# A normalisation on another engine, expert numbers read four at a time, and a new order of the steps, in a two-layer attention and expert kernel

## The chip, the cores and the metric

One core of a Trainium2 chip. The metric is the device time of one execution in microseconds. The core has a tensor engine (PE in the profile), a vector engine (DVE), a scalar engine (ACT), GpSimd (POOL) and SyncE (SP), which issues transfers and does no arithmetic. Each engine runs its own instructions strictly in the order in which they were written for it; engines wait for each other through semaphores.

## The reference, cut to what matters

```python
# x: (16, 256, 128); 16 batches of 256 tokens of 128 numbers
x = _layernorm(x + _L0_attn_ref(x, w_q, w_k, w_v, w_o))
x = _layernorm(x + _L0_ffn_ref(x, ...))

def _L0_attn_ref(x, w_q, w_k, w_v, w_o):     # 16 query heads, 4 key heads of 8 numbers
    q, k, v = heads(x @ w_q), heads(x @ w_k), heads(x @ w_v)
    q, k = rope(rms_norm(q)), rope(rms_norm(k))
    scores = tanh(q k^T / sqrt(8) / 50) * 50          # causal mask
    return softmax(scores) v @ w_o

def _L0_ffn_ref(x, ...):
    hn = _layernorm(x, ln1_g, ln1_b)                  # 16 heads of 8, no mask
    x = x + softmax((hn @ wq + bq)(hn @ wk + bk)^T / sqrt(8)) (hn @ wv + bv) @ wo + bo
    hn2 = _layernorm(x, ln2_g, ln2_b)
    idx = argmax(hn2 @ gate_w + gate_b)               # one of 8 experts for each token
    mid = relu(hn2 @ w1[idx] + b1[idx])               # 128 -> 512
    return x + mid @ w2[idx] + b2[idx]                # 512 -> 128
```

## The kernel before

The work is cut into named steps. A step's name begins with a letter for its stage: `a` projects and rotates queries and keys of a batch, `b` makes the scores of the first attention and its exponentials, `c` its output, residual and moments; `d` and `e` do the same for the second attention, with the row maxima (`d_mx` on PE, `d_max` on DVE, line L1379) ahead of the exponentials; `f` finishes a batch: output, residual, second normalisation, choice of the expert, and the row that each token gets. `n` is the batch, 0 to 15.

The experts work on slots. A slot is a tile of at most 128 tokens that chose the same expert. The step `f_scatter` writes each batch's normalised rows, 264 numbers each, to a table in device memory (`routed_rows`), sorted by expert, and `p_plan` works out four times (after batches 7, 11, 14 and 15) which slots can run: for each the expert's number and the first row, kept as integers in a tile `slots`. There are 39 slots; the last plan, after batch 15, has slots 23 to 38, and `JOINED` is 23. For a slot `s`, SP loads its rows (`g_row`, L700 and L701) and the expert's first weights (`g_w`, L706 and L707); PE transposes the rows (`g_hT`, L1010), ACT scales them (`g_hTc`, L1151), PE multiplies up (`g_up`, L1025) and down (`g_down`, L1037) with ACT's relu between (`g_mid`); DVE adds the residual and takes the moments (`g_z`), POOL the inverse root (`g_rs`, L1686), DVE normalises (`g_y`, L1545), and POOL stores the rows to the output by their token numbers (`g_out`, L1691). Buffers of `t_row` turn over every eight slots, so `g_row(s)` waits for the store of slot `s - 8`.

A transfer's address that is known only at run time takes a register: SP loads it from the tile `slots` (a load, a bounds calculation, an assertion) ahead of each transfer. PE and ACT load the expert's number in the same way, once for each slot.

The second normalisation of a batch: DVE takes mean and variance (`f_mo`, L1294 and L1298) into the tile `mv3`, which has one buffer; POOL adds epsilon and takes the inverse root (`f_pow`, L1659 and L1661) into `rl3`; DVE subtracts the mean and multiplies (`f_ln`, L1314) into the tile `row`; POOL adds the residual half of the row (`f_res`) and scatters it (`f_scatter`, L1680). `c_pow` and `c_x1` (L1643, L1653) are the same normalisation for the first layer, with the negated mean as a tile of its own, on POOL.

What sets the order is a table, `ORDER`: for each step name a rank for each batch or slot. All steps are sorted by rank, and each engine is given its own steps in that order. Among the steps are fillers (`w_fill`, L754 and L757): matmuls of a constant tile into a bank that nobody reads yet; the table says where they stand on PE. Results of PE go to rings of banks (`ring_s`, `ring_p`, two banks each), taken in the order of the table.

Of the kernel before, what the change touches and what calls it, by code (L numbers as in the profile page):

```python
# [109 lines left out]
def wait_turn(eng, sem, n, buffers, each):  # L110
# [11 lines left out]
JOINED = PLANS[LAST][1]  # L122
TILE_SHAPE = dict(c_pv="columns", f_pv="columns")
# [6 lines left out]
    "a_add": (41, 100, 212, 289, 393, 551, 669, 780, 906, 1045, 1168, 1294, 1436, 1534, 1721, 1831),  # L130
    "a_kT": (127, 174, 268, 397, 514, 643, 717, 861, 971, 1126, 1256, 1397, 1551, 1629, 1778, 1914),
    "a_kTc": (129, 176, 272, 399, 516, 646, 721, 865, 974, 1138, 1258, 1403, 1553, 1633, 1780, 1921),
    "a_load": (0, 38, 37, 35, 40, 242, 487, 612, 691, 877, 1007, 1115, 1243, 1360, 1547, 1590),
    "a_pow": (198, 283, 403, 529, 645, 772, 892, 1043, 1173, 1278, 1433, 1540, 1719, 1828),
    "a_qT": (126, 167, 263, 369, 489, 588, 708, 829, 954, 1105, 1235, 1374, 1524, 1613, 1762, 1884),
    "a_qTc": (128, 170, 266, 373, 499, 603, 712, 842, 958, 1112, 1241, 1377, 1529, 1622, 1767, 1896),
    "a_qkv": (33, 96, 188, 271, 375, 496, 621, 756, 875, 999, 1135, 1264, 1401, 1507, 1661, 1791),
    "a_red": (39, 101, 196, 278, 391, 517, 638, 764, 885, 1040, 1151, 1276, 1428, 1517, 1696, 1805),
    "a_root": (42, 130),
    "a_rope": (36, 99, 209, 282, 383, 508, 641, 770, 889, 1013, 1154, 1280, 1422, 1521, 1679, 1809),  # L140
    "a_split": (81, 138, 245, 320, 427, 561, 677, 799, 934, 1083, 1201, 1340, 1499, 1572, 1742, 1854),
    "a_sq": (34, 97, 193, 275, 379, 498, 626, 760, 883, 1006, 1149, 1270, 1414, 1512, 1672, 1794),
    "a_stack": (98, 147, 254, 334, 433, 570, 686, 815, 943, 1091, 1209, 1349, 1509, 1588, 1751, 1872),
    "a_xT": (23, 79, 152, 241, 299, 420, 538, 745, 802, 908, 1097, 1191, 1337, 1440, 1606, 1720),
    "a_xTc": (24, 82, 172, 246, 336, 452, 565, 753, 810, 917, 1100, 1228, 1348, 1467, 1620, 1743),
# [22 lines left out]
    "c_mo": (236, 333, 419, 593, 694, 824, 942, 1072, 1227, 1362, 1510, 1599, 1732, 1899, 2041, 2169),  # L168
    "c_o": (215, 294, 401, 528, 660, 796, 895, 1026, 1188, 1304, 1442, 1536, 1692, 1817, 2005, 2116),
    "c_oT": (222, 300, 406, 534, 676, 800, 910, 1031, 1212, 1323, 1462, 1562, 1700, 1832, 2012, 2121),  # L170
    "c_oTc": (224, 302, 408, 539, 680, 809, 913, 1055, 1214, 1325, 1466, 1569, 1705, 1837, 2017, 2124),
    "c_ob": (211, 291, 392, 515, 657, 792, 891, 1020, 1186, 1298, 1435, 1530, 1687, 1811, 1997, 2112),
    "c_pow": (247, 358, 444, 601, 705, 833, 957, 1102, 1232, 1378, 1532, 1640, 1768, 1904, 2047, 2171),
# [1549 lines left out]
```

## Time and profile before

| | |
|---|---|
| median of three timed runs | 567.4 us (565.55, 567.4, 571.3) |
| the profiled execution | 562.17 us, of which its span is 560.4 us |
| instructions in the trace | 15315 |
| mean granted PE clock over the span | 0.974 of full |
| busy share: PE, DVE, ACT, POOL | 88%, 79%, 72%, 59% |

The span runs from the first instruction of the program to the last. PE's busy time includes the fillers, and its matmuls overlap in the pipeline, so a busy PE need not be at its peak. The first 26 us load weights and start batch 0; from about 30 to 500 us batches overlap, three or four stages at a time, with slots of the first plans between them; after 500 us only slots run.

### The profile page before, as it was taken

To read this page: it belongs to the slowest core of one execution; us is meant where nothing else is said; L and a number is where in the kernel's file an instruction comes from. 1 tells how busy PE (TensorE), PEld (TensorE's weight loads), DVE (VectorE), ACT (ScalarE), POOL (GpSimd) and SP (SyncE) were. 2 spreads that over 40 slices of the span, in tenths; PEclk is the share of its full clock that TensorE was granted. 3 is DMA by queue.
4 is the path that set the end of the run, shared out by engine and by line. 5 is a ranking of instruction groups with operands and counts; after the bars stand their busy time and mean duration, and the time that the engine had idled before them with its cause. 6 is when DMAs were issued, how large, how long until landed. Compare 5 with 4: busy or idle time off the path is not lost.

```text
span 560.4 us, 15315 instructions
## 1 busy us (share of the span) xinstructions
PE 493.4 (88%) x5313; PEld 302.6 (54%) x5313; DVE 444.1 (79%) x1185; ACT 405.2 (72%) x566; POOL 329.0 (59%) x617
## 2 busy tenths in 40 slices
PE   3988799898999899999998999998999998988981
PEld 2754444445445454546444556565655565677881
DVE  0737968998898799898987999999999887674542
ACT  1297858887997888979897899796887373635650
POOL 4257643547666454764764757747765264375654
PEclk9999889999999899999998999999999999999986
DMA  5802000000100000100113320000133059367540
GB/s 133 257 2 79 11 2 1 12 1 19 46 2 30 2 11 3 39 13 11 40 33 95 90 85 21 17 7 6 41 110 94 7 172 320 114 192 195 148 126 13
DMA packets 32915, 36.44 MB, mean 65 GB/s; under 512 B 8338, under 2 KB 24888, under 8 KB 32712
## 3 DMA queue, kind: packets, MB, share of 16 engines
q1 hardware_dynamic: 28796, 27.71, 17.2%
q0 software_dynamic: 2784, 6.43, 3.3%
q10 hardware_dynamic: 1260, 1.32, 0.8%
q8 instruction: 44, 0.72, 0.6%
q14 instruction: 31, 0.25, 0.2%
HBM read 22.51 MB, written 13.23 MB: 64 GB/s over the span
## 4 chain that ended last, share of the span: by engine, by line
PE 39%; DVE 24%; issue 11%; ACT 11%; DMA 6%; POOL 5%; SPq 3%; POOLq 0%; DVEq 0%; ACTq 0%
DVE mx L1379 9%; PE out L933 8%; ACT p L1075 4%; PE ring_s L919 4%; PE ring_s L901 3%; PE out L818 3%; ACT p L1129 3%; ACT p L1081 3%; PE ring_p L757 2%; PE ring_p L1037 2%; DMA qs<-mT 2%; PE ring_p L872 2%; PE ring_s L805 2%; PE ring_p L770 1%; DMA t_row<-routed_rows 1%
## 5 line engine op out<-in xcount | busy, mean ns | idle before, releaser
L1379 DVE TENSOR_REDUCE mx<-ring_s 128x4 f32<-128x1024 f32 x128 | 153.9, 1218 | 16.8 <-PE ring_s L901 15.4
L1129 ACT ACTIVATE p<-ring_s 128x1024 f32<-128x1024 f32 x128 | 126.9, 1031 | 26.1 <-PE ring_s L919 25.3
L1620 POOL TENSOR_SCALAR_AFFINE_SELECT p<-p 128x512 f32<-128x512 f32 (+1 forms) x96 | 75.2, 797 | 61.8 <-ACT p L1081 61.3
L1075 ACT ACTIVATE p<-ring_s 128x1024 f32<-128x1024 f32 x96 | 97.0, 1028 | 14.1 <-PE ring_s L805 13.6
L1081 ACT ACTIVATE p<-p 128x2048 f32<-128x2048 f32 x64 | 94.5, 1489 | 0.3
L933 PE MATMUL out<-p,v 128*32 128x256 f32 x1024 | 69.7, 396 | 1.6 <-DVE rb L1441 0.9
L901 PE MATMUL ring_s<-kc,qs 32*128 32x256 f16 x512 | 48.2, 278 | 8.8 <-DVE mx L1379 3.7
L1691 POOL DMA_INDIRECT out<-t_y,t_row x39 | 40.4, 1035 | 26.2 <-DVE t_y L1545 17.1
L1624 POOL TENSOR_SCALAR stack<-stack 128x256 f16<-128x256 f16 (+2 forms) x80 | 29.2, 386 | 40.0 <-DVE stack L1256 22.5
L919 PE MATMUL ring_s<-qs,kc 32*128 32x256 f16 x512 | 45.4, 272 | 5.8 <-DMA qs<-mT 2.2
L1037 PE MATMUL ring_p<-w_down,t_midT 128*128 x312 | 45.0, 289 | 0.0
L933 PEld LDWEIGHTS out<-p,v 128*32 128x32 f32 x1024 | 28.5, 112 | 26.1 <-issue 12.7
L818 PE MATMUL out<-p,v 128*32 128x256 f32 x512 | 41.0, 393 | 0.5 <-DVE r L1305 0.2
L1680 POOL DMA_INDIRECT routed_rows<-row,pos x32 | 33.0, 1032 | 13.7 <-issue 8.0
L805 PE MATMUL ring_s<-qs,kT 32*128 32x512 f16 x192 | 36.2, 386 | 4.9 <-ACT p L1075 2.3
L1037 PEld LDWEIGHTS ring_p<-w_down,t_midT 128*128 128x128 f32 x312 | 38.8, 195 | 0.8
L757 PE MATMUL ring_p<-blank 128*128 128x256 f16 x204 | 29.4, 287 | 9.3 <-DMA w_qkv<-in_L_attn_w_v 9.3
L1686 POOL TENSOR_TENSOR t_rs<-t_ve,small 128x1 f32<-128x1 f32 x39 | 22.4, 580 | 25.8 <-DVE t_ve L1538 25.3
L901 PEld LDWEIGHTS ring_s<-kc,qs 32*128 32x128 f16 x512 | 14.7, 93 | 37.5 <-DVE mx L1379 15.0
L1151 ACT ACTIVATE t_hT<-ring_p,ln_cols 128x128 f32<-128x128 f32 x39 | 17.9, 459 | 18.8 <-PE ring_p L1010 18.8
L919 PEld LDWEIGHTS ring_s<-qs,kc 32*128 32x128 f16 x512 | 14.5, 92 | 28.6 <-ACT p L1129 8.0
L872 PE MATMUL ring_p<-w_qkv,hnT 128*128 128x384 f32 x64 | 28.4, 535 | 0.9 <-DVE out_parts L1345 0.5
(210 smaller groups left out, 1029.6 us busy)
## 6 DMA issues: line engine op xcount, KB each, us to landing
w_up<-in_L_ffn_w SPq DMA_DIRECT2D x39, 256.0 KB, 2.9
routed_rows<-padrow SPq DMA_DIRECT2D x8, 660.0 KB
t_row<-routed_rows SPq DMA_DIRECT2D x39, 132.0 KB, 2.4
xs<-in_L_attn_x SPq DMA_DIRECT2D x16, 128.0 KB, 2.2
pick_bits<-in_c_pick SPq DMA_DIRECT2D x1, 1024.0 KB, 6.5
routed_rows<-padrow SPq DMA_DIRECT2D x7, 132.0 KB, 2.1
out<-t_y,t_row POOLq DMA_INDIRECT x39, 2.8
routed_rows<-row,pos POOLq DMA_INDIRECT x32
```

The source lines that it names most:

```text
L757: nc.tensor.matmul(spare[:, 0:256], blank[:, 0:P], blank[:, 0:256], start=True, stop=True)
L805: mm = nc.tensor.matmul(bank(f"b_sc{u}", n)[:, j * 512:(j + 1) * 512], kT1[32 * i:32 * i + 32, n % 2, keys * P:(keys + 1) * P], rows, star ...
L818: nc.tensor.matmul(out1[32 * c:32 * c + 32, half * S:(half + 1) * S], v1[:, n % 2, 0, i, v, :], p1[:, 3 * half + g, j * 512 + v * S:j * 51 ...
L901: mm = nc.tensor.matmul(bank(f"d_mx{j}", n)[:, z * 512 + g * S:z * 512 + (g + 1) * S], qs2[32 * i:32 * i + 32, n % 2, 2 * k + g, t * P:(t ...
L919: mm = nc.tensor.matmul(bank(f"e_sc{u}", n)[:, j * 512 + v * S:j * 512 + (v + 1) * S], kc2[32 * i:32 * i + 32, n % 2, g, keys * P:(keys + ...
L933: mm = nc.tensor.matmul(out2[32 * c:32 * c + 32, half * S:(half + 1) * S], v2[:, n % 2, keys, 8 * half + 2 * c + v, :], p2[:, u, at:at + S ...
L1037: mm = nc.tensor.matmul(bank("g_down", s)[:, 0:D], t_midT[:, s % 2, c * P:(c + 1) * P], w_down[:, bass.ds(e * FF + c * P, D)], start=False ...
L1075: nc.scalar.activation(p1[:, u], bank(f"b_sc{u}", n)[:], ACT.Tanh, scale=float(ISQ / CAP)).then_inc(b_s.sem, 1)
L1081: nc.scalar.activation(at, at, ACT.Exp, scale=CAP).then_inc(b_x.sem, 1)
L1129: nc.scalar.activation(p2[:, u], bank(f"e_sc{u}", n)[:], ACT.Exp, scale=float(ISQ)).then_inc(e_s.sem, 1)
L1379: nc.vector.tensor_reduce(mx2[:, t, 2 * pair:2 * pair + 2, 2 * k:2 * k + 2], bank(f"d_mx{j}", n)[:].rearrange("p (z g s) -> p z g s", z=2, ...
L1620: nc.gpsimd.affine_select(out=w, in_=w, compare_op=ALU.is_ge, fill=0.0, base=0, pattern=[[0, w.shape[1]], [1, P]], channel_multiplier=-1). ...
```

## The change

Four things change.

`f_ln` moves from DVE to POOL: two instructions for each batch, as addition of a negated mean and multiplication. `f_pow` gets one more instruction, which negates the mean into a new tile `minus3`. Its semaphore is now POOL's (`row_p`), and `f_mo(n)` on DVE waits for it.

For slots from 23 on, SP, PE and ACT read four entries of `slots` with one load, without the bounds calculation and the assertion, and keep them in registers.

`ORDER` is written anew: every step keeps its name and number of instances, but nearly all ranks differ.

There are 191 fillers where there were 209.

```diff
+FOUR = 4
 ORDER = {
...
-    "a_xT": (23, 79, 152, 241, 299, 420, 538, 745, 802, 908, 1097, 1191, 1337, 1440, 1606, 1720),
...
+        minus3 = sb("minus3", [P, T])
...
-        row_v = steps("row_v", "row")
...
-        f_p = steps("f_p", "ve rstd sum id")
+        f_p = steps("f_p", "ve minus rstd sum id")
+        row_p = steps("row_p", "row")
...
+        def load_slots(engine, which, s, top):
+
+            s -= (s - JOINED) % FOUR
+            _, values = nc.values_load_multi_w_load_instructions(
+                slots[0:1, which, s:s + FOUR], engines=[engine], min_val=0, max_val=top,
+                skip_runtime_bounds_check_because="the plan clamps the expert, and sums of tile counts bound the row")
+            return dict(zip(range(s, s + FOUR), values))
...
-                at = sp.value_load(slots[0:1, 1, s:s + 1], min_val=0, max_val=ROWS - P)
+                if s < JOINED:
+                    at = sp.value_load(slots[0:1, 1, s:s + 1], min_val=0, max_val=ROWS - P)
+                else:
+                    if s not in row_of:
+                        row_of.update(load_slots(mybir.EngineType.SP, 1, s, ROWS - P))
+                    at = row_of.pop(s)
...
-                e = sp.value_load(slots[0:1, 0, s:s + 1], min_val=0, max_val=E - 1)
+                if s < JOINED:
+                    e = sp.value_load(slots[0:1, 0, s:s + 1], min_val=0, max_val=E - 1)
+                else:
+                    if s not in up_of:
+                        up_of.update(load_slots(mybir.EngineType.SP, 0, s, E - 1))
+                    e = up_of.pop(s)
...
-                if s >= JOINED:
-                    expert_of[s] = pe.value_load(slots[0:1, 0, s:s + 1], min_val=0, max_val=E - 1)
+                if s >= JOINED and s not in expert_of:
+                    expert_of.update(load_slots(mybir.EngineType.PE, 0, s, E - 1))
...
-                wait(dve, row_v, n - 1, "row")
+                wait(dve, row_p, n - 1, "row")
                 moments(r2[:, n % 2], st3, mv3, n, f_v)
-
-            def f_ln(n):
-                dve.wait_ge(f_p.sem, f_p.upto(n, "rstd"))
-                if n >= 2:
-                    wait_turn(dve, rows_out[n % 2], n - 2, 2, 16 * T)
-                norm(lambda t: row[:, n % 2, t, 0:D], r2[:, n % 2], mv3, rl3).then_inc(row_v.sem, 1)
...
+                nc.gpsimd.tensor_scalar(minus3[:], mv3[:, :, 0], -1.0, 0.0, ALU.mult, ALU.add).then_inc(f_p.sem, 1)
                 pool.wait_ge(f_p.sem, f_p.upto(n, "ve"))
                 nc.gpsimd.tensor_tensor(rl3[:], ve3[:], half[:, 0:T], ALU.pow).then_inc(f_p.sem, 1)
+
+            def f_ln(n):
+                pool.wait_ge(f_p.sem, f_p.upto(n, "rstd"))
+                if n >= 2:
+                    wait_turn(pool, rows_out[n % 2], n - 2, 2, 16 * T)
+                for t in range(T):
+                    last = nc.gpsimd.tensor_scalar(row[:, n % 2, t, 0:D], r2[:, n % 2, t, :], minus3[:, t:t + 1], rl3[:, t:t + 1],
+                                                   ALU.add, ALU.mult)
+                last.then_inc(row_p.sem, 1)
```

PE at the start of the program, before. `ring_p<-blank` are fillers, `ident,xs` transposes a batch of x, `w_qkv,xT` projects it, `identh,stack` transposes the rotated queries of batch 0:

```order
L757 MATMUL ring_p<-blank 128x256 x22
L763 MATMUL ring_p<-ident,xs 128x128 x2
L757 MATMUL ring_p<-blank 128x256 x8
L770 MATMUL ring_p<-w_qkv,xT 128x192 x2
L757 MATMUL ring_p<-blank 128x256 x36
L763 MATMUL ring_p<-ident,xs 128x128 x2
L757 MATMUL ring_p<-blank 128x256 x13
L770 MATMUL ring_p<-w_qkv,xT 128x192 x2
L757 MATMUL ring_p<-blank 128x256 x24
L781 MATMUL ring_p<-identh,stack 128x128 x8
```

PE at the same place, after (line numbers are larger by 21):

```order
L778 MATMUL ring_p<-blank 128x256
L784 MATMUL ring_p<-ident,xs 128x128 x2
L778 MATMUL ring_p<-blank 128x256 x6
L791 MATMUL ring_p<-w_qkv,xT 128x192 x2
L778 MATMUL ring_p<-blank 128x256 x5
L784 MATMUL ring_p<-ident,xs 128x128 x2
L778 MATMUL ring_p<-blank 128x256 x11
L791 MATMUL ring_p<-w_qkv,xT 128x192 x2
L778 MATMUL ring_p<-blank 128x256 x4
L784 MATMUL ring_p<-ident,xs 128x128 x2
L778 MATMUL ring_p<-blank 128x256
L802 MATMUL ring_p<-identh,stack 128x128 x8
```

The fillers ahead of the transposed queries fall from 103 to 28, and a third batch's transpose comes ahead of them.

SP in the last plan, before; ISA stands for the bounds calculation, the assertion and the address:

```order
L706 TENSOR_LOAD slots
L706 ISA x2
L707 ISA
L707 DMA w_up<-in_L_ffn_w 128x512
L700 TENSOR_LOAD slots
L700 ISA x2
L701 ISA
L701 DMA t_row<-routed_rows 128x264
```

SP in the last plan, after, where a second load of four has just been made (L614 is in the helper, L728 loads weights, L717 rows):

```order
L614 TENSOR_LOAD slots
L717 ISA
L717 DMA t_row<-routed_rows 128x264
L728 ISA
L728 DMA w_up<-in_L_ffn_w 128x512
L717 ISA
L717 DMA t_row<-routed_rows 128x264
L728 ISA
L728 DMA w_up<-in_L_ffn_w 128x512
```

One load stands for four, and two of the three small instructions ahead of each transfer are gone.

POOL at the end of batch 15, before: the inverse root, the residual half of the row, two output stores, and the scatter:

```order
L1659 TENSOR_SCALAR ve<-mv 128x2
L1661 TENSOR_TENSOR rl<-ve,small 128x2
L1667 TENSOR_TENSOR row<-x,r 128x2x128
L1670 TENSOR_SCALAR row<-small 128x2
L1691 DMA out<-t_y,t_row 4096x128 x2
L1680 DMA routed_rows<-row,pos 34688x264 x2
```

POOL at the same place, after:

```order
L1668 TENSOR_SCALAR ve<-mv 128x2
L1669 TENSOR_SCALAR minus<-mv 128x2
L1671 TENSOR_TENSOR rl<-ve,small 128x2
L1705 TENSOR_TENSOR t_rs<-t_ve,small 128x1
L1710 DMA out<-t_y,t_row 4096x128
L1686 TENSOR_TENSOR row<-x,r 128x2x128
L1689 TENSOR_SCALAR row<-small 128x2
L1678 TENSOR_SCALAR row<-r,minus,rl 128x128 x2
L1710 DMA out<-t_y,t_row 4096x128
L1699 DMA routed_rows<-row,pos 34688x264 x2
```

The normalisation L1678 now stands in POOL's queue, behind a store and the residual, and ahead of the scatter.

## Rows read from the trace of the kernel before

**Rows 1.** Page, busy time, share of the span and instructions of each engine.

```profile
PE 493.4 (88%) x5313; PEld 302.6 (54%) x5313; DVE 444.1 (79%) x1185; ACT 405.2 (72%) x566; POOL 329.0 (59%) x617
```

**Rows 2.** Busy us by stretch: PE, PEld, DVE, ACT, POOL, then clock, DMA.

```profile
98.00:434.00 336.00, 311.34 (x3585) 174.24 (x3585) 305.98 (x760) 283.59 (x353) 213.66 (x418) 0.98 0.12 35
504.00:546.00 42.00, 37.49 (x293) 34.70 (x292) 19.47 (x80) 24.87 (x77) 25.69 (x32) 0.96 0.57 158
532.00:546.00 14.00, 12.08 (x90) 11.59 (x90) 5.59 (x25) 7.67 (x25) 7.79 (x10) 0.88 0.46 128
```

**Rows 3.** Timeline, TensorE, first 40 us: start, length, engine, line, operation.

```profile
9.28 4.08 PE L757 MATMUL ring_p<-blank 128*128 128x256 f16 x22 [9.28 <-DMA w_qkv<-in_L_attn_w_v]
13.19 0.38 PE L763 MATMUL ring_p<-ident,xs 128*128 128x128 f32 x2
14.28 0.82 PE L770 MATMUL ring_p<-w_qkv,xT 128*128 128x192 f32 x4
14.94 4.09 PE L757 MATMUL ring_p<-blank 128*128 128x256 f16 x36
23.77 0.61 PE L781 MATMUL ring_p<-identh,stack 128*128 128x128 f16 x8
```

**Rows 4.** Timeline, VectorE, GpSimd and ScalarE, first 40 us.

```profile
15.71 0.29 DVE L1206 COPY v<-ring_p 128x128 f32<-128x128 f32 x1 [5.31 <-ACT sq L1069]
...
21.75 1.18 POOL L1624 TENSOR_SCALAR stack<-stack 128x256 f16<-128x256 f16 x4 [3.88 <-DVE stack L1256]
...
25.89 4.69 ACT L1075 ACTIVATE p<-ring_s 128x1024 f32<-128x1024 f32 x5 [4.09 <-PE ring_s L805]
```

**Rows 5.** Groups by line: busy us, mean ns of one, idle before.

```profile
L1314 DVE TENSOR_SCALAR row<-r,mv,rl 128x128 f32<-128x128 f32 x32 | 12.2, 428 | 0.6 <-POOL rl L1661 0.6
...
L1653 POOL TENSOR_SCALAR x<-r,minus,rl 128x128 f32<-128x128 f32 x32 | 15.2, 478 | 0.2
L1643 POOL TENSOR_SCALAR minus<-mv 128x2 f32<-128x2 f32 x16 | 3.2, 201 | 0.3
```

**Rows 6.** Single lines: duration in ns, least, median and most.

```profile
L1314 DVE TENSOR_SCALAR row<-r,mv,rl x32: 334/342/1124, 110.6 to 494.7; 128x128 f32<-128x128 f32 x32
...
L1653 POOL TENSOR_SCALAR x<-r,minus,rl x32: 437/446/957, 62.6 to 472.0; 128x128 f32<-128x128 f32 x32
```

**Rows 7.** Chain of waits, VectorE's normalisation on it: first and last of five.

```profile
207.39 0.91 DVE row L1314 x2
...
494.48 0.59 DVE row L1314 x2
```

**Rows 8.** Busy time by stretch, around two falls of the clock (columns as before).

```profile
60.00:80.00 20.00, 17.26 (x157) 8.04 (x154) 16.10 (x28) 11.26 (x17) 9.80 (x18) 0.83 0.03 8
186.00:196.00 10.00, 8.29 (x89) 3.73 (x89) 7.68 (x22) 7.64 (x10) 3.73 (x10) 0.83 0.00 1
```

**Rows 9.** Chain of waits in the tail: SyncE's queue, two issues in a row.

```profile
506.48 0.28 SPq L706
506.80 0.15 SPq L706
507.22 0.33 SPq L707
507.74 0.27 SPq L700
```

**Rows 10.** SyncE's register load, one line: ns, least, median and most.

```profile
L700 SPq TENSOR_LOAD <-slots x39: 262/273/932, 295.0 to 539.2; - x39
```

**Rows 11.** Chain of waits in the tail: the transfers on it.

```profile
513.24 2.70 DMA t_row<-routed_rows
525.29 3.96 DMA out<-t_y,t_row
```

**Rows 12.** GpSimd's output stores, one line: ns, then us to landing.

```profile
L1691 POOL DMA_INDIRECT out<-t_y,t_row x39: 966/1034/1120, 348.9 to 553.3; - x39
DMA to landing us min/median/max: 2.1/2.8/4.4
```

More of the change, by code:

```diff
@@ L135 @@
[L135 to L140, printed above, removed]
@@ L168 @@
[L168 to L172, printed above, removed]
@@ L296 @@
[L296 to L309 removed]
[9 rows of a table removed]
+    "a_add": (31, 48, 147, 233, 339, 496, 614, 722, 840, 1010, 1176, 1270, 1412, 1506, 1678, 1825),
@@ new lines @@
+    "a_kT": (55, 103, 171, 319, 438, 555, 672, 781, 916, 1074, 1206, 1353, 1504, 1599, 1737, 1881),
+    "a_kTc": (56, 108, 177, 320, 441, 565, 675, 787, 922, 1076, 1211, 1369, 1505, 1604, 1740, 1882),
+    "a_load": (217, 2, 15, 33, 166, 288, 446, 558, 660, 777, 969, 1120, 1193, 1322, 1460, 1569),
+    "a_pow": (126, 225, 326, 488, 613, 731, 836, 997, 1178, 1298, 1451, 1517, 1708, 1831),
+    "a_qT": (52, 98, 170, 307, 414, 519, 651, 769, 912, 1065, 1196, 1333, 1487, 1561, 1736, 1851),
+    "a_qTc": (54, 99, 172, 318, 421, 539, 663, 772, 921, 1071, 1202, 1336, 1494, 1574, 1739, 1871),
@@ new lines @@
+    "a_qkv": (11, 36, 105, 187, 294, 423, 561, 685, 809, 941, 1084, 1222, 1363, 1474, 1627, 1759),
+    "a_red": (20, 50, 123, 201, 315, 451, 575, 712, 829, 966, 1106, 1253, 1407, 1495, 1680, 1778),
+    "a_root": (40, 63),
+    "a_rope": (22, 46, 124, 202, 312, 435, 584, 705, 835, 972, 1110, 1241, 1397, 1493, 1642, 1775),
+    "a_split": (42, 89, 150, 240, 350, 497, 616, 744, 879, 1032, 1183, 1314, 1480, 1534, 1710, 1836),
+    "a_sq": (17, 44, 113, 193, 299, 434, 563, 689, 816, 954, 1093, 1229, 1380, 1481, 1636, 1760),
@@ new lines @@
+    "a_stack": (47, 91, 158, 269, 374, 505, 635, 763, 896, 1042, 1195, 1316, 1486, 1554, 1713, 1839),
+    "a_xT": (3, 19, 45, 117, 276, 348, 461, 609, 730, 858, 990, 1153, 1258, 1409, 1579, 1683),
+    "a_xTc": (10, 21, 51, 122, 286, 380, 491, 610, 735, 898, 1016, 1157, 1267, 1413, 1592, 1690),
[22 rows of a table added]
+    "c_mo": (159, 251, 358, 482, 637, 758, 881, 1028, 1205, 1331, 1489, 1558, 1727, 1862, 2030, 2107),
+    "c_o": (132, 211, 296, 463, 598, 729, 845, 976, 1137, 1265, 1398, 1502, 1661, 1799, 1981, 2080),
@@ new lines @@
+    "c_sum": (125, 196, 287, 442, 580, 711, 827, 960, 1107, 1259, 1390, 1483, 1644, 1784, 1970, 2069),
+    "c_x1": (221, 341, 425, 506, 706, 891, 1023, 1169, 1339, 1484, 1585, 1687, 1883, 1951, 2137, 2312),
+    "c_y": (148, 243, 316, 476, 628, 747, 864, 1008, 1159, 1303, 1434, 1532, 1679, 1835, 1993, 2095),
+    "d_b0": (180, 282, 405, 547, 669, 788, 928, 1066, 1215, 1351, 1522, 1616, 1749, 1896, 2051, 2150),
+    "d_b1": (183, 291, 413, 549, 686, 800, 940, 1080, 1220, 1356, 1523, 1617, 1765, 1904, 2053, 2162),
@@ new lines @@
+    "d_hi": (185, 301, 420, 573, 697, 808, 943, 1083, 1223, 1359, 1529, 1637, 1767, 1906, 2057, 2164),
+    "d_kT": (203, 331, 453, 588, 716, 847, 979, 1115, 1248, 1403, 1546, 1674, 1788, 1947, 2068, 2194),
+    "d_kTc": (207, 336, 460, 595, 724, 853, 982, 1122, 1251, 1405, 1553, 1688, 1794, 1955, 2075, 2197),
+    "d_lo": (191, 310, 424, 574, 700, 810, 949, 1090, 1228, 1364, 1533, 1657, 1771, 1923, 2058, 2169),
+    "d_m": (297, 409, 540, 679, 823, 948, 1064, 1210, 1334, 1478, 1665, 1811, 1929, 2039, 2156, 2262),
@@ new lines @@
+    "p_bT": (208,),
+    "p_bTc": (227,),
+    "p_bias": (153,),
+    "p_fold0": (84,),
+    "p_fold1": (129,),
+    "p_fold2": (137,),
+    "p_fold3": (149,),
+    "p_folds0": (90,),
+    "p_folds1": (136,),
+    "p_gain": (43,),
+    "p_parts": (323,),
+    "p_plan": (1392, 1959, 2300, 2381),
+    "p_rows": (852,),
+    "p_scale": (121,),
+    "p_turn": (141,),
+    "q_pad0": (2195,),
+    "q_pad1": (2205,),
+    "q_pad2": (2220,),
+    "q_pad3": (2221,),
+    "q_pad4": (2230,),
+    "q_pad5": (2258,),
@@ L319 @@
+    "q_pad6": (2274,),
+    "q_pad7": (2284,),
+        "w_fill": (1, 4, 5, 6, 7, 8, 9, 12, 13, 14, 16, 18, 23, 24, 25, 26, 27, 28, 29, 30, 32, 34, 35, 37, 38, 39,
[8 rows of a table added]
 }
@@ L657, in _ @@
         def _(sp):
+            row_of, up_of = {}, {}
             def load_x(n):
@@ L1152, in g_hTc @@
                                      bias=ln_cols[:, 3:4]).then_inc(hT_s.sem, 1)
-                if s >= JOINED:
-                    expert_of[s] = act.value_load(slots[0:1, 0, s:s + 1], min_val=0, max_val=E - 1)
+                if s >= JOINED and s not in expert_of:
+                    expert_of.update(load_slots(mybir.EngineType.Activation, 0, s, E - 1))
             def g_mid(s):
@@ L1310, in c_mo @@
                 moments(r1[:, n % 2], st1, mv1[:, n % 2], n, c_v)
-            def norm(dst, src, mv, rl):
-                for t in range(T):
-                    last = nc.vector.tensor_scalar(dst(t), src[:, t, :], mv[:, t, 0:1], rl[:, t:t + 1],
-                                                   ALU.subtract, ALU.mult)
-                return last
             def p_folds(n, j):
@@ L1677, in f_scatter @@
                 pool.wait_ge(f_p.sem, f_p.upto(n, "id"))
-                pool.wait_ge(row_v.sem, row_v.upto(n, "row"))
+                pool.wait_ge(row_p.sem, row_p.upto(n, "row"))
                 for t in range(T):
```

176 lines of the change are left out of this document (68 added, 108 removed), and 141 rows, old and new, of the table ORDER.

## The prediction

> **What bounds the kernel now.** I read the page first: TensorE (PE) is busy 88% of the span, VectorE (DVE) 79%, GpSimd (POOL) 59% [rows 1]. Then the stretches, because the shares hide three stages. From 98 to 434 us the batches run in steady state: PE is busy 311 and DVE 306 of 336 us, so two engines are nearly full at once, 25 and 30 us of idle time are all there is, and POOL with 214 us has room [rows 2]. In the tail, where only the experts' slots are left, no compute engine is full: in the 42 us from 504 PE idles 4.5 us and DVE is busy less than half [rows 2]. The chain of waits says why: there it runs along SyncE's (SP's) own queue, register load after register load, with a transfer now and then [rows 9, 11]. At the start, the timeline of PE shows filler matmuls standing in front of real ones [rows 3].
>
> The profiled execution took 562.2 us, 560.4 of it the span. The three timed runs have their median at 567.4, 5.2 more. I make the sum on the profiled execution and take the same microseconds off the median.
>
> **The start: fewer fillers ahead of the first batch.** Before batch 0's query transpose (L781) PE has 22 + 8 + 36 + 13 + 24 = 103 fillers, afterwards 28. The first transpose of x waits for 22 of them: they begin at 9.28, it begins at 13.19 [rows 3]. One filler takes 4.08/22 = 0.185 us while the clock is low and 4.09/36 = 0.114 us later [rows 3]. In the new order one filler (0.19), the transpose at low clock (twice 0.38), six fillers (1.1) and the projection at low clock (twice 0.82) follow from 9.28: it ends at 13.0 instead of 15.10, 2.1 us earlier, or 2.9 to 3 if the clock rises on the way. From there to the transposed queries the path is DVE's rotation and square root, from 15.71, then POOL's stacking, 21.75 to 22.93 [rows 4], whose lengths do not hang on PE. Then L781 started 0.84 us late, at 23.77, behind the last fillers [rows 3]; only one stands there now. That is 2.9 to 3.8 us. Against it, PE has little to do in the 5 us before, so the transposes and the first scores may run at the low clock: 1.2 us at most (0.61 for L781 and about as much for what follows it). I take **2.5 us**, ends 1.7 and 3.8. ScalarE's first long run, from 25.89 [rows 4], moves with it.
>
> **The normalisation of the expert rows moves from DVE to POOL.** DVE loses 32 instructions, 12.2 us busy [rows 5]. It does not lose 12.2 us of path: on the chain of waits L1314 stands five times with 3.7 us in all [rows 7]. POOL gains 32 x 0.478 (L1653 is the same operation on the same shape there) and 16 small negations x 0.201 [rows 5]: 15.3 + 3.2 = 18.5 us, which its idle time covers, and each negation delays the inverse root behind it by 0.2 us; on the chain that is perhaps three times, 0.6. The path loses 3.7 - 0.6, so **3 us**. The ends: 12.2, if all of DVE's time is worth its length, since DVE is nearly full, and 0, if PE is as late as DVE was. What is late next in steady state is PE in any case.
> Here a rule speaks against the change. An operation on either engine is sometimes held up: L1314 takes 334 ns at least and 1124 at most on DVE, L1653 437 to 957 on POOL [rows 6]. If each of the 32 new POOL passes held DVE for its 0.478 us, DVE would be given back 12.2 us and charged 15.3; at the chain's share (3.7/12.2 = 0.3) the term turns from -3 into +1. That is a rival below. The Trainium skill, page "Perfetto Trace Analysis", section "Optimizing Scalar/DVE Operations", has the rule: the two engines share an SBUF port, so moving work between them might not help. The spread of rows 6 agrees with a shared resource but does not show who held it.
>
> **The new order and its fillers.** All steps stand in another order; the table of ranks is new throughout. What can be priced is the fillers: 209 before, 191 now, and outside the start 106 before, 163 now, mostly one or two at a time between two steps. 57 x 0.114 = 6.5 us if PE never has a gap there; it has 25 us of gaps. In return the clock may fall less often: around 70 us the granted clock averages 0.83 over 20 us, which is 6.8 us at 1.2 GHz, around 190 (and alike at 250 and 300) 0.83 over 10 us, 3.4 us each, always after PE had idled [rows 8]. 17 us at half speed cost at most 8.5. I take **0**, ends +6.5 and -8.5.
>
> **The tail: one register load for four slots.** Each of SP's issues in the tail repeats every 1.2 us: a load (0.28), a bounds calculation (0.15), an address, the transfer's issue (0.33) and small steps between [rows 9]. Load and bounds, with what lies between, take 0.6 of it, from 506.48 to about 507.06. The 32 issues of the last plan's 16 slots take 32 x 1.2 = 38 us; now 32 x 0.6 = 19, and eight loads of four words, each between 0.27 (one load's median [rows 10]) and four times that, 2 to 9 us. I take the lower price, since what is repeated in a single load is its start. Either way SP stops being the bound: 21 to 28 us for 16 slots, or 1.3 to 1.8 each, where it took 2.4; PE's 293 matmuls from 504 on [rows 2] are 16.3 slots of 18, at 2.3 us busy each. So the exact price decides nothing, and what is late next is PE.
> The Trainium skill, page "DMA: Bandwidth & Descriptors", section "Latency and other measured facts", gives a register load a floor of about 600 ns, amortised by loading four at a time. This trace has 0.27 us, so by the page eight loads would be an estimated 4.8 us, within those ends.
> What can be won is PE's idle time in the tail, 4.5 us, and the low clock from 532 on (0.88 over 14 us, so 3.4 us at half speed, 1.7 lost) that follows a wait for rows [rows 2]: 6.2 us. Two things eat of it. A row load must wait until the store of eight slots earlier has landed: one such landing, 3.96 us, is already on the chain [rows 11], and stores take 1.03 us of POOL each and land 2.8 us later [rows 12]. And in the last batch POOL now normalises (2 x 0.478) ahead of its scatter, which delays the first rows of the last plan by 1 us. I take **4 us**, ends 6.2 and 0. The same batching on PE and ScalarE saves sequencer time that lies beside other work: nothing.
>
> **Sum.** 2.5 + 3 + 0 + 4 = 9.5 us: 552.7 for an execution like the profiled one, and 567.4 - 9.5 = **558 us** for the median, 1.7% faster.
>
> **Rivals.**
> *The fillers lie on the path.* PE is as full as DVE, and every filler that meets no gap costs 0.114 us: 558 + 6.5 = 564.4. For it: 93% busy PE. Against it: each stands where the order expects a wait.
> *The two engines hold each other up,* as priced above: +1 for -3, 562.
> *The stores hold the tail.* If row loads wait for landed stores as long as they waited for SP, the batching does not show: +4, 562.
> *The new wait makes it slower.* DVE's moments of batch n now wait for POOL's normalisation of batch n-1, because the mean and variance have one buffer. Before, that was DVE's own earlier instruction. Behind the waiting instruction stands all of DVE's queue, above all the row maxima, for which PE waits in turn. POOL's queue is in order too: ahead of the normalisation may stand a mask, a store or a root. In the order it is tight for batches 1, 6 and 14. The price is 15 waits x the delay; at 0.63 us each it eats the 9.5 us, and with one POOL pair (0.96) and part of a mask, 1.5 us, it is 22.5: 567.4 - 9.5 + 22.5 = 580. Against it: POOL is free 36% of the steady state.
>
> **How the numbers follow.** My forecast, with the cases still faster than it, gets 0.60; the fillers 0.12, the shared resource 0.08, the stores 0.07; the new wait 0.13. About 1% (5.7 us) is what a measurement of this kernel can tell from no change. The three middle rivals come out within it, so the chances are 0.60 faster, 0.27 within 1%, 0.13 slower. For the range I let the forecast's own terms reach halfway to their good ends (3.2 + 7.6 + 4.3 + 5.1 = 20 us, 547, rounded to 546) and the other way past the fillers' case with a lost tail (564.4 + 4), to 570; beyond that lies most of the slower rival. 546 to 570.
>
> **What would show it.** Right: ScalarE's first run (L1075 before) starts 2 to 4 us earlier; DVE's busy time falls by about 12 and POOL's rises by 18; SP's issues in the tail come 0.6 us apart and the chain there runs along PE or the stores; PE idles under 2 us in the 40 us before its last matmul. Wrong: idle time on DVE ahead of the moments ended by POOL's row write; a PE busier by 6 us in steady state with no shorter stage; more falls of the clock than five between start and end. The prediction as a whole fails if the steady state, 336 of 560 us, moves by more than 10 us either way by its new order, which no row of this trace can price.

## The result, and the profile after

The changed kernel takes 549.5 us in the median (545.71 to 550.07, four runs) where before takes 566.5 (565.4 to 571.3): a ratio of 0.967 [0.961, 0.973]. Ratios, here and below, are taken over all runs but the few slow ones, so they differ a little from the ratio of the medians (0.970 here). The forecast was 558, 1.7% faster; the gain is 3.3%. Direction and range hold, the size is about half of what came. The profiled execution took 550.07 us, of which the span is 548.3.

The page of after, busy time, which answers to [rows 1]:

```profile
PE 488.7 (89%) x5301; PEld 302.8 (55%) x5301; DVE 433.9 (79%) x1153; ACT 404.6 (74%) x566; POOL 346.7 (63%) x665
```

DVE has lost 10.2 us and POOL has gained 17.7, close to the forecast (12 and 18). The stretches of after say where the time went; columns as in [rows 2], from and to, length, busy time of PE, PEld, DVE, ACT and POOL, granted clock, DMA share and GB/s:

```profile
72.50:194.30 121.80, 117.95 (x1385) 63.27 (x1384) 110.21 (x252) 110.02 (x133) 80.50 (x173) 1.00 0.05 13
98.00:434.00 336.00, 320.97 (x3768) 186.39 (x3767) 305.47 (x754) 286.07 (x361) 230.90 (x463) 1.00 0.13 37
504.00:534.00 30.00, 26.51 (x215) 24.16 (x215) 14.74 (x62) 17.95 (x59) 18.55 (x25) 1.00 0.50 142
```

The first row runs from the row maxima of batch 0 to those of batch 5 (step `d_nm`, L1401). The same stretch of before (L1386 to L1386), same view:

```profile
73.20:205.90 132.70, 119.74 (x1388) 62.29 (x1387) 114.42 (x261) 112.24 (x135) 78.03 (x164) 0.98 0.04 12
```

The stretch is 10.9 us shorter. PE idles 132.70 - 119.74 = 13.0 us before and 3.9 after. But PE's busy time counts fillers, and the new order has more of them here, 20 before and 47 + 8 after. The same stretches, for the line of most fillers alone (L757 before, L778 after):

```profile
73.20:205.90 132.70, 3.39 (x20) 1.55 (x20) 0.98 0.04 12
72.50:194.30 121.80, 10.72 (x47) 3.63 (x47) 1.00 0.05 13
```

Where a filler overlaps other matmuls it fills no gap. With the fillers taken out, PE idles 15.7 us before and 8.7 after, so the new order closes 7.0 us of gaps. The other 3.9 us are busy time that is gone from the stretch: 38 matmuls that the new order has outside it, and a fall of the clock (0.98 against 1.00).

In the wider row, from 98 to 434 us, PE does 3768 matmuls, fillers included, instead of 3585 [rows 2]. In the row from 504 on PE still idles 3.5 of 30 us.

From batch 5 on the two kernels drift apart slowly. Step by step, after is ahead of before by 0.7 us at the maxima of batch 0, 11.6 at batch 5, 15.5 at batch 12, 11.9 at the last scatter and 12.1 at the end. So in this execution the start gave next to nothing, five batches gave 11 us, and the tail held what there was. Why some 4 us are lost again ahead of the last scatter was not tried.

The start of after, TensorE's timeline (start, length, operation, and in brackets the wait and what ended it), which answers to [rows 3]:

```profile
9.40 0.63 PE L784 MATMUL ring_p<-ident,xs 128*128 128x128 f32 x2
...
18.22 0.69 PE L784 MATMUL ring_p<-ident,xs 128*128 128x128 f32 x2 [4.60 <-DMA xs<-in_L_attn_x]
18.70 2.55 PE L778 MATMUL ring_p<-blank 128*128 128x256 f16 x11
...
24.37 0.61 PE L802 MATMUL ring_p<-identh,stack 128*128 128x128 f16 x8
```

Batch 0 starts 3.8 us earlier (9.40 against 13.19). But the transpose of batch 1 stands ahead of the queries of batch 0 in PE's queue, and PE waits 4.6 us for its x. The eleven fillers behind it take 0.23 us each, and the granted clock is 0.50 from 18.70 to 21.25. (In `after_again`, below, they take as long while the clock is recorded as 1.00, so that record does not tell of every slow pace in the start.) The transposed queries come at 24.37, later than the 23.77 of before.

The register loads of after: the four-word load on SyncE, ScalarE and PE (ns, least, median, most), beside [rows 10]:

```profile
L614 SPq TENSOR_LOAD <-slots x8: 862/893/1107, 485.9 to 518.7; - x8
L614 ACTq TENSOR_LOAD <-slots x4: 912/1025/1119, 494.5 to 523.3; - x4
L614 PEldq TENSOR_LOAD <-slots x4: 997/1002/1017, 495.0 to 525.3; - x4
```

SyncE's issues stand 0.58 us apart, as forecast (timeline of its queue in after):

```profile
504.04 0.33 SPq L717 DMA_DIRECT2D t_row<-routed_rows  x1
504.62 0.33 SPq L728 DMA_DIRECT2D w_up<-in_L_ffn_w  x1
```

The chain of waits in after's tail no longer runs along SyncE ([rows 9]) but, from 502 to 522 us, along a ring of three steps on two engines:

```profile
502.68 0.97 POOL out L1710
503.66 0.59 POOL t_rs L1705
504.28 0.36 DVE t_y L1554
504.69 0.74 issue
505.44 1.03 POOL out L1710
506.50 0.59 POOL t_rs L1705
507.12 0.36 DVE t_y L1554
507.52 0.73 issue
508.25 1.03 POOL out L1710
```

POOL's inverse root, DVE's normalisation and POOL's store follow each other, 2.8 us for each slot, because the next root stands behind the store in POOL's queue. My sum had named PE as the next bound; my signs allowed for the stores, not for the root.

### The profile page after: what moved, and what is told of

Read it like the earlier page. It is cut to its first block and busy times, and to the rows that moved or that the text cites. A ratio compares the mean times of both kernels' runs of the same rounds, so it can differ in the third digit from the quotient of the medians.

```text
span 548.3 us, 15131 instructions
## 1 busy us (share of the span) xinstructions
PE 488.7 (89%) x5301; PEld 302.8 (55%) x5301; DVE 433.9 (79%) x1153; ACT 404.6 (74%) x566; POOL 346.7 (63%) x665
## 3 DMA queue, kind: packets, MB, share of 16 engines
q1 hardware_dynamic: 28796, 27.71, 17.7%
## 5 line engine op out<-in xcount | busy, mean ns | idle before, releaser
L954 PE MATMUL out<-p,v 128*32 128x256 f32 x1024 | 67.2, 388 | 0.2 <-DVE rb L1450 0.2
L778 PE MATMUL ring_p<-blank 128*128 128x256 f16 x184 | 40.5, 303 | 10.0 <-DMA w_qkv<-in_L_attn_w_v 9.2
L839 PE MATMUL out<-p,v 128*32 128x256 f32 x512 | 41.3, 394 | 1.3 <-POOL p L1629 0.7
L922 PEld LDWEIGHTS ring_s<-kc,qs 32*128 32x128 f16 x512 | 14.8, 92 | 31.2 <-issue 12.2
L778 PEld LDWEIGHTS ring_p<-blank 128*128 128x128 f16 x184 | 17.4, 108 | 25.8 <-issue 11.1
L940 PEld LDWEIGHTS ring_s<-qs,kc 32*128 32x128 f16 x512 | 16.2, 93 | 23.3 <-issue 6.2
```

Source lines behind the costliest of these rows:

```text
L778: nc.tensor.matmul(spare[:, 0:256], blank[:, 0:P], blank[:, 0:256], start=True, stop=True)
L839: nc.tensor.matmul(out1[32 * c:32 * c + 32, half * S:(half + 1) * S], v1[:, n % 2, 0, i, v, :], p1[:, 3 * half + g, j * 512 + v * S:j * 51 ...
L922: mm = nc.tensor.matmul(bank(f"d_mx{j}", n)[:, z * 512 + g * S:z * 512 + (g + 1) * S], qs2[32 * i:32 * i + 32, n % 2, 2 * k + g, t * P:(t ...
L940: mm = nc.tensor.matmul(bank(f"e_sc{u}", n)[:, j * 512 + v * S:j * 512 + (v + 1) * S], kc2[32 * i:32 * i + 32, n % 2, g, keys * P:(keys + ...
L954: mm = nc.tensor.matmul(out2[32 * c:32 * c + 32, half * S:(half + 1) * S], v2[:, n % 2, keys, 8 * half + 2 * c + v, :], p2[:, u, at:at + S ...
```

## The experiments

Theory O: the gain comes from where the steps stand. Rival R: it is DVE's relief of 12.2 us. Rival C: the fillers keep the clock up. The ratios below are to runs of before on the same chip, with 95% intervals. Only `after_nofill` leaves something out, fillers whose result nobody reads; all others compute everything.

| kernel | median, us | ratio to before |
|---|---|---|
| `ln_alone` | 569.1 | 1.011 [1.004, 1.018] |
| `order_alone` | 563.0 | 1.001 [0.997, 1.005] |
| `order_ln_near` | 559.9 | 0.991 [0.987, 0.995] |
| `after_single` | 550.9 | 0.979 [0.973, 0.985] |
| `l_alone` | 560.6 | 0.993 [0.990, 0.996] |
| `after_nofill` | 550.7 | 0.975 [0.969, 0.981] |
| `new_then_old` | 551.7 | 0.977 [0.971, 0.984] |
| `old_then_new` | 561.9 | 0.996 [0.993, 1.000] |
| `cut_d0` | 559.3 | 0.991 [0.987, 0.994] |
| `cut_d2` | 559.0 | 0.988 [0.977, 0.999] |
| `middle_only` | 557.3 | 0.990 [0.983, 0.996] |
| `early_x` | 548.0 | 0.972 [0.966, 0.978] |
| `after_again` | 545.2 | 0.968 [0.962, 0.974] |
| `mix_four` | 548.4 | 0.969 [0.962, 0.976] |
| `mix_all` | 553.8 | 0.979 [0.972, 0.985] |
| `rs_first` | 548.2 | 0.970 [0.965, 0.975] |
| `mix_rs` | 546.0 | 0.963 [0.958, 0.969] |
| `mix_rows10` | 546.7 | 0.967 [0.963, 0.970] |

### Each part alone

`ln_alone`:

```diff
-ORDER, load_slots of after
+ORDER and value_load of before (f_ln stays on POOL)
```

> The kernel before with one part of the change alone: f_ln on POOL (with the negated mean); order, fillers and single register loads as before. Theory R (relief): what the steady state won, 14 of the 17 us, is DVE's time, 12.2 us less of f_ln; then this kernel takes 555 to 558 us where before takes 566.5, and the milestones of batches 3 to 12 move forward here too. Theory O (order): the gain comes from where the steps stand; then DVE's relief alone gives the 3 us of the prediction or less, 562 to 567, or is slower, since this order was not made for the normalisation on POOL (the new-wait rival: 580).

Measured: 1.1% slower. R falls: the row maxima of every batch up to 11 come within 1.5 us of those of before, and the end comes 4.4 us later. DVE's busy time falls from 444.1 to 437.8, half of the 12.2 us taken from it.

`order_alone`:

```diff
-f_ln on POOL, load_slots
+f_ln on DVE (its ranks in the new ORDER), value_load
```

> The kernel after without its other two parts: the new order and fillers, but f_ln on DVE (at the ranks that the new order has for it) and single register loads. Theory O: most of the gain is here, 551 to 556 us. Theory R: DVE has its 12.2 us again and the gain goes with them, 560 to 566. DVE's busy time should be that of before, 444, in either case.

Measured: no gain in all, but not by R's way. The trace is ahead by 12.2 us at batch 5 and 14.5 at batch 12, with f_ln on DVE, and loses all of it in the last batches (2.6 ahead at the last scatter, 0.4 behind at the end). So the new order earns the steady state's gain without DVE's relief. What costs it later is likely f_ln's place: POOL's scatter waits 17.7 us for f_ln's row in all, where in before it waits 2.6.

`order_ln_near`:

```diff
 order_alone, f_ln in DVE's queue:
-at the ranks made for POOL (29, 7, 18, 17, ... DVE steps behind f_mo)
+as many DVE steps behind f_mo as before (8, 8, 8, 30, ...)
```

> order_alone with one thing moved: f_ln stands on DVE as many DVE steps behind f_mo as in the kernel before (it stood at the ranks made for POOL, and POOL's scatter waited 17.7 us for it in order_alone). If the engine of f_ln matters only by where it stands in the queue, the end comes forward as in after_single: 549 to 554 us. If DVE's 12.2 us count once DVE has few gaps left, batches 12 to 15 lose their lead again as in order_alone (15.0 us ahead at batch 13, 2.6 at the last scatter) and it takes 560 to 564.

Measured: 0.9% faster, close to the second of the two expectations. The lead is 13.9 us at batch 8 and 9.9 at batch 9. Its DVE timeline there:

```profile
272.42 1.36 DVE L1304 TENSOR_SCALAR row<-r,mv,rl 128x128 f32<-128x128 f32 x2 [0.60 <-POOL rl L1651]
```

and its TensorE timeline:

```profile
276.28 0.20 PE L967 MATMUL out<-hot,beforeh 128*128 128x16 f16 x1 [2.38 <-DVE hot L1424]
```

DVE waits 0.6 us for POOL's root and then normalises for 1.36, ahead of the choice of the expert; PE stands 2.4 us for that choice (`hot`), and then runs at 0.50 of the clock for 10 us (its windows):

```profile
276.20:286.20 10.00, 9.92 (x83) 3.54 (x83) 5.47 (x30) 5.08 (x7) 3.06 (x3) 0.50 0.29 84
```

With a wait of 2.4 us came up to 5 more at half speed. In this order f_ln off DVE's queue is worth the 0.991 against 0.979 of `after_single`; in the old one it costs. That the whole difference comes by such waits is argued from this one place, not shown.

`after_single` and `l_alone`, the tail's batching taken away and by itself:

```diff
-load_slots(engine, ...) for slots from 23 on     # after_single
+value_load for each slot
```

> The kernel after with one register load for each slot and transfer on SP, PE and ACT, as before; order, fillers and the normalisation on POOL as after. If the batching is worth the 4 us that the prediction gave it, 553 to 554 us; if the stores and landings set the tail's pace whatever SP does, as the after trace suggests (the last plan took 51.4 us from slot 23 to slot 38 of its moments where before took 50.5), 548 to 551, the same as after.

> The kernel before with the reading of four entries at once alone: old order, f_ln on DVE. The prediction gave the batching 4 us (ends 0 and 6.2); between after_single and after_again the traces give it 5.0 from the last scatter to the end. If it is worth that by itself, 560 to 562; if it is worth it only in the new order, whose tail is otherwise slower (66.2 us from the last scatter to the end in after_single, 63.4 in before), 564 to 566.

Measured: l_alone 0.7% faster, 4.1 us [2.4, 5.7], what the prediction gave it; after_single some 1.1% behind after. From the last scatter to the end before takes 63.4 us, l_alone 60.3, after_single 66.2 and after_again 61.2: the new order's tail is slower by itself, which hid the batching in my first reading of after's tail.

`after_nofill`:

```diff
-    "w_fill": (1, 4, 5, ... 2374),      # 191
+    "w_fill": (1, 4, 5, ... 53),        # the first 29
```

> The kernel after with the 29 fillers that stand ahead of batch 0's first scores alone; the 162 others are left out, the order of all other steps unchanged. Theory C (clock): the fillers keep the clock up (after has no fall between 68 and 447 us, before had four); without them falls come back, each 3.4 us or more at half speed, 1.7 us lost each, and some seven of them give 558 to 563. If the fillers lie on the path (0.114 us each), up to 18 us faster, 531 to 545. Theory O or R: neither, 547 to 552.

Measured: as after, perhaps a little slower. The five batches take 120.8 us without fillers, 121.8 with them (windows of `after_nofill`; it has no filler here):

```profile
71.80:192.60 120.80, 112.80 (x1330) 60.12 (x1329) 109.82 (x252) 109.84 (x133) 80.75 (x173) 1.00 0.05 13
```

PE idles 8.0 us, where before it idles 13.0 with 20 fillers in its gaps: the order closes gaps without them. C falls as the source of the gain, and so does my rival of fillers on the path. The fillers do raise the clock a little: its mean over the span is 0.959 to 0.969 in the four runs without them and 0.972 to 0.983 in those of after.

### Where in the order

The orders are cut at a step and joined, with the fillers of each part:

```diff
+i = new.index(("d_nm", 5))                     # new_then_old
+order = new[:i + 1] + [s for s in old if s not in new[:i + 1]]
```

`old_then_new` swaps the two (with f_ln on POOL and four loads, as after); `cut_d0` and `cut_d2` cut at batch 0 and 2; `middle_only` is old up to batch 0, new up to batch 5, old again. In all but `old_then_new` f_ln is on DVE and loads are single.

> A mixed order: the new one up to the row maxima of batch 5 (d_nm, about 195 us), the old one for all that is left; f_ln on DVE, single register loads. If the steady state's gain is a closing of gaps while the pipeline fills (order_alone was 12.2 us ahead at this point and only 14.5 at batch 12), this kernel keeps 10 to 12 us to the end: 551 to 556. If the new order earns a little in every batch, or the old order brings its own phase back, it keeps half or less: 559 to 564. Slower than before if the seam costs more than a batch's gap, 570.

> The mirror image of new_then_old: the old order up to the row maxima of batch 5, the new one from there, with f_ln on POOL and four loads at once as in after. If the first part of the order earns the steady state's gain, this kernel has only what is left: the tail's batching (3 to 5 us) and the falls of the clock that the old order has after 206 us (two of 3.4 us, 3.4 lost at half speed): 557 to 562 where before takes 565.5. If the new order earns in every batch, or the normalisation on POOL does, 552 to 556.

> The new order up to the row maxima of batch 0 alone (d_nm, about 70 us), the old one from there; f_ln on DVE and single loads as before. If the start earns it, it keeps new_then_old's 2.3%: 551 to 553. If the gain is the closing of PE's waits between batch 0 and batch 5, it has the start's 3 to 4 us and then the old order's 11 us of waits again: 560 to 563.

> The same with the seam at the row maxima of batch 2 (about 117 us). By the closing of waits (4.1 of the 11.6 us of PE's waits lie before this point): about 7.5 us in all, 557 to 560. By the start: 551 to 553.

> The old order up to the row maxima of batch 0, the new one from there to those of batch 5, then the old one again. If the new stretch closes PE's waits by itself, 554 to 558 (7 to 10 us). If it needs the new start ahead of it, since the batches stand otherwise towards each other when it begins, 562 to 566, and then PE's waits between the two points stay at 10 us or more.

Measured: the first 195 us of the new order give 2.3% on a kernel that is otherwise before, the rest of it with the other two parts 0.4%. The start gives 5.1 us [3.2, 7.1], the stretch of five batches by itself 5.9 [2.0, 9.7], and it doesn't need the new start; on top of the new start it gives some 1.4% (0.977 against 0.991). `cut_d2` lies between and separates nothing by its time (0.988 [0.977, 0.999]). The stretch in `cut_d0`, then in `middle_only` (windows):

```profile
69.90:199.80 129.90, 116.94 (x1370) 61.57 (x1372) 114.62 (x261) 112.13 (x135) 78.30 (x164) 1.00 0.04 13
```

```profile
74.00:198.60 124.60, 120.06 (x1416) 64.23 (x1415) 111.97 (x259) 110.77 (x134) 77.48 (x163) 1.00 0.04 13
```

PE idles 13.0 us in the old order and 4.5 in the new, at a clock of 1.00 in both; without fillers 15.7 and 9.6, so 6.1 us of gaps close, and the stretch is 5.3 us shorter with 11 more matmuls that are not fillers. In `cut_d2` the idle time, fillers counted as work, is 9.4 us, in `new_then_old` 4.3: each piece of the new order closes gaps of its own. (The expectations' 11.6 and 2.2 us count only the gaps whose releaser the timeline names.) Who waited for whom there shows in the waits of before (who, for whom, us in all, times, longest):

```profile
ACT p L1129 <- PE ring_s L919: 6.7, 12, 1.8
...
DVE mx L1379 <- PE ring_s L901: 6.0, 11, 1.5
...
PEld ring_s L901 <- DVE mx L1379: 3.8, 10, 0.5
...
PEld ring_s L805 <- DVE mx L1379: 3.1, 7, 0.7
```

and of after, same stretch:

```profile
ACT p L1150 <- PE ring_s L940: 3.6, 9, 0.8
...
PEld ring_s L826 <- DVE mx L1394: 2.6, 7, 0.5
...
DVE mx L1394 <- PE ring_s L922: 2.3, 6, 0.5
...
PEld ring_s L922 <- DVE mx L1394: 2.1, 7, 0.4
```

In before DVE's maxima wait for PE's scores and PE for DVE's maxima, in turn, through the two banks of `ring_s`; in after the one is 2.3 us instead of 6.0, the other 4.7 instead of 6.9. ScalarE's exponentials (`p`) waited for scores in the same way. On PE's side the fall from 6.9 to 4.7 comes mostly from fillers that stand in the waits; in `after_nofill`, whose stretch takes no longer, the sum is 6.2:

```profile
PEld ring_s L818 <- DVE mx L1386: 3.4, 8, 0.8
...
PEld ring_s L914 <- DVE mx L1386: 2.8, 9, 0.5
...
DVE mx L1386 <- PE ring_s L914: 2.1, 5, 0.5
```

So what these rows show closed is the others' wait for PE. That the gaps close is shown; which of the waits set the length of the stretch is not.

`mix_four` and `mix_all` add the other parts to `new_then_old`:

```diff
 new_then_old
+load_slots                # mix_four
+f_ln on POOL              # mix_all only
```

> new_then_old with one thing added, the four loads at once; f_ln stays on DVE. If the first 195 us of the new order and the batching are the whole gain of the change, 546 to 549, the same as after within 1%. If the rest of the new order or f_ln on POOL is needed as well, 551.

> mix_four with f_ln on POOL: all of the change but for the order after the row maxima of batch 5. If f_ln's engine is worth nothing where its place in DVE's queue does no harm, the same as mix_four. If it costs in the old order what ln_alone showed (1.1%, 6 us), 553 to 555. If it helps, as between order_ln_near and after_single (9 us), 540 to 544, faster than after.

Measured: `mix_four` equals after within the intervals, so the first 195 us and the batching are enough for the whole gain. f_ln on POOL takes about 1% away again here, as in `ln_alone`, though the two intervals overlap. Why it costs in the old order is not settled. In `mix_all` 4.2 of the 5.2 us are lost after the last scatter, around which its clock is low for 10.2 us; in the 14 us ahead of that PE waits 2.2 us for rows, and not at all in `mix_four`. Whether f_ln delays those rows was not tried.

### The start once more

```diff
+            load_x(1)                  # early_x: ahead of the bias loads
             for dst, src in BIASES:
...
-                if n > 0:
+                if n > 1:
                     load_x(n)
```

> The kernel after with the load of batch 1's x issued ahead of the eleven bias loads on SP instead of behind them, 5.2 us earlier. In the profile of after PE stood 4.6 us for this x, to 18.2 us, and the transposed queries of batch 0 came at 24.4 (in after_single the x came at 16.1 and the queries at 21.8; before had 23.8). If that wait is what took the start's gain away, the queries come at about 20.7, behind POOL's stacking alone, and the kernel is 1 to 3.7 us faster than after; if something else is late there (the clock, DVE), no difference.

> The kernel after itself, unchanged, in the same runs as early_x, for the comparison: 546 to 550 us, and a second look at the start: whether the x of batch 1 comes at 18.2 us again and the clock is low there.

Measured: no gain over after_again, a miss. The wait is gone; TensorE's timeline in `early_x`:

```profile
13.18 0.38 PE L785 MATMUL ring_p<-ident,xs 128*128 128x128 f32 x2
...
20.61 0.62 PE L803 MATMUL ring_p<-identh,stack 128*128 128x128 f16 x8
```

and in `after_again`, unchanged from after:

```profile
15.97 0.69 PE L784 MATMUL ring_p<-ident,xs 128*128 128x128 f32 x2 [2.36 <-DMA xs<-in_L_attn_x]
...
22.12 0.61 PE L802 MATMUL ring_p<-identh,stack 128*128 128x128 f16 x8
```

The queries come 1.5 us earlier, and at the maxima of batch 0 both are 4.3 to 4.4 us ahead of before. The clock can account for what takes it back: from the first filler to those maxima, some 59 us, it averages 0.91 in `early_x` and 0.97 in `after_again`, a difference of at most some 3.5 us. The unchanged kernel has its x at 15.97 in one execution and at 18.22 in another, with 22.12 and 24.37 for the queries: the start of after's profile was an unlucky one, with the longest wait for this x of all the profiles that have the new start (2.2 to 4.6 us where it stands behind the bias loads).

### The tail once more

```diff
 rs_first: POOL's queue, slots from 23 on
-rs23 out23 rs24 out24 rs25 out25
+rs23 rs24 out23 rs25 out24 rs26 out25
```

`mix_rs` is the same in `mix_four`; `mix_rows10` gives `mix_rs` ten buffers of `t_row`.

> The kernel after, where on POOL the inverse root of slot s + 1 stands ahead of the store of slot s for every slot from 23 on (nine stores move one place back). In after's tail nine slots pass one by one at 2.8 us each (root 0.58, to DVE and back 1.2, store 1.03), while two roots together cost 2.04 a slot and PE 2.3. If that ring sets the tail's pace, nine times 0.5 us or 4 to 5 us less: 541 to 545 where after has 545 to 549. If PE or the row loads do (a row waits for the landing of the store of eight slots earlier, now issued a little later), the same as after or up to 2 us more.

> mix_four with the same change in its tail (six stores move one place back): by the ring 2 to 3 us less than its 548, else the same.

> mix_rs with ten buffers of t_row instead of eight, so that a row load waits for the store of ten slots earlier. If the landing of stores holds the tail once POOL's ring is gone, PE's waits for rows in the last 50 us (3.4 us at one place in rs_first) and the fall of the clock behind them go, 2 to 5 us less than mix_rs: 541 to 544. If PE itself or POOL's 2 us a slot is the bound by now, the same 546.

Measured: none differs from after or `mix_four` by more than the intervals. In `rs_first` the ring is gone (stores 1.8 us apart from 504.25 to 509.78), but the time comes back at once. Its chain:

```profile
504.25 5.38 DMA out<-t_y,t_row
...
509.72 0.86 SPq L584
...
510.75 2.07 DMA t_row<-routed_rows
```

and its TensorE there:

```profile
512.87 0.47 PE L1001 MATMUL ring_p<-ident,t_row 128*128 128x128 f32 x1 [3.42 <-DMA t_row<-routed_rows]
```

A store takes 5.4 us to land, the load of four words stands behind it, then the rows: PE waits 3.4 us, and its clock is 0.50 from 512.0 to 518.8. In `mix_rows10` the chain of the tail runs along PE's matmuls, at some 2 us a slot, and in `mix_rs` PE waits 1.0 us for rows; there PE is the bound by these two traces, so a longer loop has little to give.

## Why the prediction missed the size

The step that failed is the third: "I take **0**" for the new order, with the reason that "what can be priced is the fillers". The runs show in its place that the order itself closes gaps of PE: the stretch of five batches alone is worth 5.9 us [2.0, 9.7] (`middle_only`), and start and stretch together 2.3% (`new_then_old`) of the 3.3%. The rows to see it were there: 25 us of PE idle in steady state [rows 2], with DVE as full as PE. I used them only as cover for fillers and never as a stock that another order could close. In the first five batches alone 13.0 us of gaps stood, 15.7 without the fillers in them, and 7.0 of these closed. My end of -8.5 was reasoned from the clock; gaps were not in it. The clock is no rival for the whole: over the span it averages 0.973 in after's profile and 0.974 in before's. Of the falls at 190, 250 and 300 us [rows 8] after shows none, 10.2 us at half speed, at most 5.1 us, but it has others in the start and after 446 us; and `middle_only` against `cut_d0` shows 6.1 us of gaps closing at an equal clock. The prediction's own sign of failing came: from the maxima of batch 0 to those of batch 12 after gains 14.8 us on before, more than the 10 it allowed the steady state.

The other steps:
- **The start, -2.5 (1.7 to 3.8).** Mechanism right, perhaps too small: `cut_d0` measures 5.1 [3.2, 7.1] to the end, and its profile is 3.3 us ahead at the maxima of batch 0, within my ends. What I missed is batch 1's x, for which the whole queue waits; it takes from the gain, and in after's profile it took most of it. A filler's 0.185 us "while the clock is low" was a mean over two paces: the first 14 or so of the 22 start 0.21 us apart, the rest 0.11, and the granted clock of before is recorded as 1.00 throughout (9.28 to 13.20).
- **The normalisation, -3.** Wrong as a term of its own: +6.4 us [2.4, 10.3] in the old order. R's reading, DVE's time at its share of the chain, doesn't hold. In the new order it is worth some 7 us (0.991 against 0.979), as argued above by what it keeps out of DVE's queue.
- **The tail, -4.** Right in size: 4.1 [2.4, 5.7]. Its price for the load was not (0.27 us; measured 0.89), and the next bound was POOL's ring, not PE: in after PE idles 3.9 us in the 40 before its last matmul, where I had said under 2 (before 4.1). Neither changed the sum.
- **The sum.** Start, stretch and batching measured alone make 5.1 + 5.9 + 4.1 = 15.1 us; after has 18.4 [15, 22] (ratio 0.9675, from both of its measurements). The rest is within the intervals.
- **The range.** That 549.5 lies in 546 to 570 is in part luck: 7.6 of the 20 us that made its lower end came from the normalisation, which gives nothing by itself.

The rivals: fillers do not lie on the path (`after_nofill`). The new wait did not come: the moments on DVE (L1315) show no idle time ahead of them in after_again. The stores stand on the tail's chain in after, yet batching still shows, and taking the ring away in `rs_first` gave nothing. That two engines hold each other up would fit in part: of 12.2 us taken off DVE, 6.3 show in `ln_alone` and 10.2 in after. The rule of the Trainium skill, page "Perfetto Trace Analysis", section "Optimizing Scalar/DVE Operations", that moving work between DVE and GpSimd might not help, agrees with `ln_alone`; whether the port is the cause was not tried.

## What to carry to other kernels

Idle time on engines that wait for each other in turn is a stock that an order can close, even where they are some 90% busy: price it, from the rows, as an end of the range, and count it without fillers, which make an engine look busier than its work does. Where an order and a placement change together, measure each in the other's absence; an engine move that loses 1% in one order won 1% in another. And measure a suspected stretch by splicing old and new order at a common step: it tells in two runs which stretch of an order earns, where shares and chains only suggest it.

## What the runs showed of the hardware

A four-word register load takes 0.89 us on SyncE, where one word takes 0.27 [rows 10], and 1.00 on PE, where one takes 0.30 (L1029 in before): four words cost 3.3 times one, so 0.21 to 0.23 us for each further word. So the batching saves little in the load itself, 4 x 0.27 against 0.89 us, and the rest in the bounds calculation and the steps around it. The Trainium skill, page "Runtime: NRT & Kernel Launch", section "Instruction fetch mechanics", has about 200 ns for each register; these rows agree.

A wait of PE of 2.4 us (`order_ln_near`) came with 0.50 of the clock, the level of 1.2 GHz, for 10.0 us behind it, and one of 3.4 (`rs_first`) with 6.8 us from its last microsecond on: if the falls are the waits' doing, such a wait costs two or three times its length. Not every wait does: one of 2.75 us in `rs_first`, up to 493.4, was followed by 10 us at 1.00.

The landing of a load of batch 1's x moved the start by 2.3 us between executions of the same kernel (15.97 and 18.22).
